# Fewer top-k blocks a unit, GpSimd's work split and placed behind the normalisations, other order and own banks at the end

**Profile.** How to read it: one execution, slowest core, us unless ns; L and a number is a source line. 1 busy time by engine, 2 the same in 40 slices (tenths; PEclk the granted TensorE clock), 3 DMA queues, 4 the chain that set the end, 5 groups by cost and what they waited for, 6 DMA issues and landing times.

```text
span 704.7 us, 17014 instructions
## 1 busy us (share of the span) xinstructions
PE 559.2 (79%) x3380; PEld 424.8 (60%) x3380; DVE 612.1 (87%) x5377; ACT 439.9 (62%) x1438; POOL 420.7 (60%) x1001
## 2 busy tenths in 40 slices
PE   8999995998978979897887898788976898875023
PEld 5787774776656667675565676566655665643022
DVE  3426799499999799999999899998995799999983
ACT  4247775775857677677486878747754676553041
POOL 2013443667575676776675967585665565867375
PEclk9769996899989899899799999979998897676655
DMA  6000010001001010010001010100100000000000
GB/s 139 1 18 19 21 30 17 1 22 27 16 19 29 18 28 18 19 28 9 22 18 30 18 30 18 29 18 17 30 17 13 7 18 7 1 13 1 13 1 26
DMA packets 23396, 14.54 MB, mean 21 GB/s; under 512 B 12682, under 2 KB 22972, under 8 KB 23228
## 3 DMA queue, kind: packets, MB, share of 16 engines
q1 hardware_dynamic: 23148, 13.19, 7.5%
q10 hardware_dynamic: 144, 0.26, 0.2%
HBM read 7.59 MB, written 3.01 MB: 15 GB/s over the span
## 4 chain that ended last, share of the span: by engine, by line
DVE 57%; PE 21%; POOL 9%; issue 7%; ACT 5%; POOLq 0%; DVEq 0%; ACTq 0%
DVE sims L884 15%; DVE best L882 10%; DVE best L887 10%; DVE left L909 6%; DVE left L904 6%; PE ps L570 3%; DVE top L907 3%; PE ps L484 3%; PE ps L506 3%; DVE top L902 3%; DVE negm L916 3%; POOL cand L1110 3%; PE ps L433 3%; PE ps L491 2%; POOL wsel L1141 1%
## 5 line engine op out<-in xcount | busy, mean ns | idle before, releaser
L884 DVE MATCH_REPLACE8 sims<-best,sims 128x64 f32<-128x64 f32 x736 | 143.5, 210 | 0.0
L739 ACT ACTIVATE probs<-ps,negm 92x92 f32<-92x92 f32 x512 | 128.6, 340 | 23.5 <-DVE negm L916 23.4
L1110 POOL TENSOR_TENSOR cand<-less 128x32 f32<-128x32 f32 (+5 forms) x506 | 123.9, 283 | 9.5 <-POOL less L1097 8.2
L570 PE MATMUL ps<-w_sim,xn2T 128*128 128x512 f32 x184 | 113.1, 701 | 3.7 <-ACT sims L792 2.6
L916 DVE TENSOR_REDUCE negm<-ps 92x4 f32<-92x368 f32 x128 | 67.5, 529 | 53.4 <-PE ps L484 53.4
L484 PE MATMUL ps<-kT,qT 128*92 128x368 f32 x256 | 112.8, 526 | 0.1
L506 PE MATMUL ps<-vx,probsT 92*92 92x17 f32 x1024 | 104.9, 236 | 0.0
L506 PEld LDWEIGHTS ps<-vx,probsT 92*92 92x92 f32 x1024 | 103.1, 175 | 0.0
L887 DVE MAX8 best<-sims 128x8 f32<-128x64 f32 x736 | 98.0, 211 | 0.0
L882 DVE MAX8 best<-sims 128x8 f32<-128x64 f32 x736 | 97.1, 210 | 0.1
L1077 POOL TENSOR_SCALAR var<-ss 128x1 f32<-128x1 f32 (+2 forms) x64 | 12.1, 190 | 136.2 <-ACT junk L767 73.8
(11 more groups left out here) (123 smaller groups left out, 1182.9 us busy)
## 6 DMA issues: line engine op xcount, KB each, us to landing
xT<-x_dram SPq DMA_DIRECT2D x32, 186.0 KB, 2.6
kT<-k_all SPq DMA_DIRECT2D x240, 11.5 KB, 1.8
out_dram<-out_sb SPq DMA_DIRECT2D x14, 192.0 KB, 2.1
sims<-qkpack_dram SPq DMA_DIRECT2D x1, 768.0 KB
w_tok<-wpack_dram ACTq DMA_DIRECT2D x1, 256.0 KB, 3.5
w_att<-wpack_dram SPq DMA_DIRECT2D x1, 256.0 KB, 6.2
out_dram<-out_sb SPq DMA_DIRECT2D x1, 128.0 KB, 1.8
out_dram<-out_sb SPq DMA_DIRECT2D x2, 64.0 KB, 1.6
```

The costliest lines, as they stand in the source:

```text
L570: mm(FB[:], xn2T[:, xslot(t), :], w_sim[:, k * HALF:(k + 1) * HALF], start=True, stop=True).then_inc(sim_ps, 1)
L739: last = run(probs[j % 2][:, i, :], S[j % 3][0:NP, i * NP:(i + 1) * NP], ACT.Exp, bias=negm[:, j % 8, i:i + 1])
L884: last = dve.match_replace(out=src, in_to_replace=best[:, at, p, h, 0:8], in_values=src, imm_value=TAKEN)
L1110: last = tt(dst, sx, sy, ALU.add)
```

**Timings so far.**

- median of three runs: 702.59 us
- profiled execution, its own time: 706.56 us
- its span: 704.7 us
- DVE busy: 612.1 us (87%), of it row maxima (L916) 67.5 us
- PE (TensorE) busy: 559.2 us (79%)
- ACT (ScalarE) busy: 439.9 us (62%)
- POOL (GpSimd) busy: 420.7 us (60%)
- mean granted TensorE clock: 0.855

**Task.**

```python
h = tok(x, W, b)                                   # [64, 92, 128], patches of 16 x 32, stride 8
h = h + attn(layernorm(h), Wq, bq, ...)            # 8 heads of 16
h = h + ffn(layernorm(h), W_q, keys, down, up)

def ffn(x, W_q, keys, down_embed, up_embed):
    q = (x @ W_q).reshape(b, n, 2, HEADS, DIM_KEY).transpose(2, 0, 1, 3, 4)
    sim = jnp.einsum('pbnhd,hkpd->pbnhk', q, keys)
    sx, ix = jax.lax.top_k(sim[0], TOPK)
    sy, iy = jax.lax.top_k(sim[1], TOPK)
    all_scores = (sx[..., :, None] + sy[..., None, :]).reshape(b, n, HEADS, TOPK * TOPK)
    scores, pk_idx = jax.lax.top_k(all_scores, TOPK)
    w_down = down_embed[pk_idx]
    w_up = up_embed[pk_idx]
    h = gelu(jnp.einsum('bnd,bnhkd->bnhk', x, w_down))
    h = jax.nn.softmax(scores, axis=-1) * h
    return jnp.einsum('bnhk,bnhkd->bnd', h, w_up)
```

**Patch.**

- `plan_blocks` deals 614 blocks over 120 units and slots instead of 115 (5.12 instead of 5.34 a unit), and a tile's first block may stand one slot earlier.
- GpSimd's `sums`, `denominators`, `select`, `weights` and `weigh` each get a position of their own (`pool_positions`), one chunk at most in a position, and for most of the kernel only at positions 2, 3, 7 and 0 of the 8 of a group. Before, `denominators` and `select` stood together, and so did `weights` and `weigh`, at any position. ScalarE's exponentials and the reciprocals on DVE move along.
- At the end the last tile uses banks of its own (W0, S0) for the transpose and the output; the residual product comes first in every `late_out`; the denominators of the last but one set are summed on DVE (`single_den`); those of the last are taken ahead of its last block (`last_den`); the last exponential of ScalarE stands ahead of an earlier copy.
- `probs_T` waits in the other order; `FILLED` is 0, so its `keep_warm` does nothing.

```diff
--- before.py
+++ after.py
@@ -36,7 +36,7 @@
 XS, XSETS = 2, 6
 XRING, HRING, GRING = 4, 4, 5
 DVE_FRONT, DVE_COPY, DVE_NORM, DVE_TAIL, DVE_PT = 2, 3, 3, 1, 5
-EARLY_FRONTS, FOLD = 2, 0
+EARLY_FRONTS, FOLD, FILLED = 2, 0, 0
 
 
 TOK, CENTER, XNT, K, Q, V = range(6)
@@ -79,12 +79,12 @@
 
 def plan_blocks():
 
-    done = [(SIM_POS[t, 1] + (1 if t == 0 else 3)) // 2 for t in range(NT)]
+    done = [(SIM_POS[t, 1] + 1) // 2 for t in range(NT)]
     order = ["first"] * 6 + ["second"] * 8
     todo = [(what, 0, i) for what, i in zip(order, [*range(6), *range(8)])] + [("first", 1, i) for i in range(6)]
     for t in range(2, NT):
         todo += [("first", t, i) for i in range(6)] + [("second", t - 1, i) for i in range(8)]
-    rate = (len(todo) - 22) / (LAST_UNIT + 3 - EARLY_SLOTS)
+    rate = (len(todo) - 22) / (LAST_UNIT + 8 - EARLY_SLOTS)
     ended, j, credit = {}, 0, 0.0
     while len(BLOCKS) < len(todo):
         credit = min(credit + (EARLY_RATE if j < EARLY_SLOTS else rate), 8.0)
@@ -120,10 +120,32 @@
     return min(j for j in DVE_UNTIL if DVE_UNTIL[j] > i)
 
 
-CAND_EXP_AT = {2 * slot_after("first", t, 5) + (8 if t < NT - 2 else 3): t for t in range(NT)}
-TOP_EXP_AT = {2 * slot_after("second", tiles[-1], 5) + 5: k for k, tiles in enumerate(LATE[:-1])}
-INVERT_DEN_AT = {slot_after("second", tiles[-1], 5) + 4: k for k, tiles in enumerate(LATE[:-2])}
-WEIGHTS_AT = {2 * slot_after("second", tiles[-1], 5) + 14: k for k, tiles in enumerate(LATE[:-2])}
+def pool_positions():
+
+    used, at = set(), {}
+
+    def take(what, i, pos):
+        while pos in used or (16 < pos < 8 * GROUPS + 12 and pos % 8 not in (2, 3, 7, 0)):
+            pos += 1
+        used.add(pos)
+        at[pos] = (what, i)
+        return pos
+
+    wish = [(2 * slot_after("first", t, 5) + (4 if t < 2 else 6), "sums", t) for t in range(NT)]
+    for k, tiles in enumerate(LATE[:-2]):
+        j = slot_after("second", tiles[-1], 5)
+        after = 2 * j + 10 if k < len(LATE) - 3 else 2 * slot_after("first", NT - 1, 5) + 7
+        wish += [(2 * j + 9, "den", k), (after, "select", k), (2 * j + 16, "weights", k), (2 * j + 17, "weigh", k)]
+    pos = {}
+    for at_least, what, i in sorted(wish):
+        pos[what, i] = take(what, i, at_least)
+    return at, pos
+
+
+POOL_AT, POOL_POS = pool_positions()
+CAND_EXP_AT = {POOL_POS["sums", t] + 3: t for t in range(NT)}
+TOP_EXP_AT = {2 * slot_after("second", tiles[-1], 5) + 6: k for k, tiles in enumerate(LATE[:-1])}
+INVERT_DEN_AT = {max(slot_after("second", tiles[-1], 5) + 5, (POOL_POS["den", k] + 1) // 2): k for k, tiles in enumerate(LATE[:-2])}
 
 
 def late_positions():
@@ -140,7 +162,7 @@
     for k, tiles in enumerate(LATE):
         wish.append((max(tail_pos(SET_OF[tiles[-1]], XN2T) + 1, 46), 0, "down", k))
         if k < len(LATE) - 2:
-            wish.append((2 * slot_after("second", tiles[-1], 5) + 17, 1, "uT", k))
+            wish.append((POOL_POS["weigh", k] + 2, 1, "uT", k))
     for at_least, _, what, k in sorted(wish):
         at[take(at_least)] = (what, k)
         if what == "uT":
@@ -149,9 +171,7 @@
 
 
 LATE_AT = late_positions()
-SUMS_AT = {2 * slot_after("first", t, 5) + (4 if t < 2 else 5): t for t in range(NT)}
-DEN_AT = {2 * slot_after("second", tiles[-1], 5) + 7: k for k, tiles in enumerate(LATE[:-2])}
-LAST_POS = max(max(LATE_AT) + 2, 2 * END + 2)
+LAST_POS = max(max(LATE_AT) + 2, 2 * END + 2, max(POOL_AT), max(CAND_EXP_AT))
 
 
 def late_end(t):
@@ -485,8 +505,10 @@
                    start=True, stop=True).then_inc(s_ps, 1)
 
             def probs_T(j):
+                wait(pe, pT_ready, j)
+                if j < FILLED:
+                    keep_warm(PT, 256)
                 pe.wait_ge(exp_ready, j + 1)
-                wait(pe, pT_ready, j)
                 for i in range(4):
                     last = tr(PT[0:NP, i * NP:(i + 1) * NP], probs[j % 2][:, i, :], ident[0:NP, 0:NP])
                 last.then_inc(pT_ps, 1)
@@ -575,23 +597,29 @@
                 mm(bank[:, 0:columns], warm[:, 0:128], warm[:, 0:columns], start=True, stop=True)
 
             def late_uT(k):
-                tiles = LATE[k]
-                if tiles[-1] == NT - 1:
+                tiles, last_tile = LATE[k], LATE[k][-1] == NT - 1
+                if last_tile:
                     pe.wait_ge(last_u, 1)
                 else:
                     pe.wait_ge(u_ready, k + 1)
                 if k == 0:
                     pe.wait_ge(u_zeroed, 1)
+                bank_of = W0 if last_tile else W1
                 for i, t in enumerate(tiles):
-                    last = tr(W1[:, i * 128:(i + 1) * 128], u[:, t % NS, :], ident[:])
+                    last = tr(bank_of[:, i * 128:(i + 1) * 128], u[:, t % NS, :], ident[:])
                 last.then_inc(uT_ps, 1)
 
             def late_out(k):
-                pe.wait_ge(uT_ready, k + 1)
+                last_tile = LATE[k][-1] == NT - 1
+                if not last_tile:
+                    pe.wait_ge(uT_ready, k + 1)
                 for i, t in enumerate(LATE[k]):
-                    at = W1[:, i * DM:(i + 1) * DM]
-                    mm(at, uT[:, i, :], w_up[:], start=True, stop=False)
-                    last = mm(at, h2T[:, tile(t)], ident[:], start=False, stop=True)
+                    at = (S0 if last_tile else W1)[:, i * DM:(i + 1) * DM]
+                    mm(at, h2T[:, tile(t)], ident[:], start=True, stop=False)
+                    if last_tile:
+                        late_uT(k)
+                        pe.wait_ge(uT_ready, k + 1)
+                    last = mm(at, uT[:, i, :], w_up[:], start=False, stop=True)
                 last.then_inc(out_ps, 1)
 
             def fold_keys(part):
@@ -671,10 +699,10 @@
                 if FOLD <= j < FOLD + 4:
                     fold_keys(j - FOLD)
             pe.wait_ge(gel_ready, len(LATE))
-            for k in (len(LATE) - 2, len(LATE) - 1):
-                pe.wait_ge(out_ready, k)
-                late_uT(k)
-                late_out(k)
+            pe.wait_ge(out_ready, len(LATE) - 2)
+            late_uT(len(LATE) - 2)
+            late_out(len(LATE) - 2)
+            late_out(len(LATE) - 1)
 
         @block.scalar
         def _(act):
@@ -804,14 +832,14 @@
             def late_uT(k):
                 n = len(LATE[k])
                 act.wait_ge(uT_ps, k + 1)
-                run(uT[:, 0:n, :], W1[:, 0:n * 128].rearrange("p (t d) -> p t d", d=128),
+                run(uT[:, 0:n, :], (W0 if LATE[k][-1] == NT - 1 else W1)[:, 0:n * 128].rearrange("p (t d) -> p t d", d=128),
                     ACT.Copy).then_inc(uT_ready, 1)
 
             def late_out(k):
                 n = len(LATE[k])
                 act.wait_ge(out_ps, k + 1)
                 wait(act, stored[k % 2], 16 * (k // 2))
-                run(out_sb[k % 2][:, 0:n, :], W1[:, 0:n * DM].rearrange("p (t d) -> p t d", d=DM),
+                run(out_sb[k % 2][:, 0:n, :], (S0 if LATE[k][-1] == NT - 1 else W1)[:, 0:n * DM].rearrange("p (t d) -> p t d", d=DM),
                     ACT.Copy).then_inc(out_ready, 1)
 
             act.dma_start(w_tok[:], wpack[:, C_TOK:C_ATT].rearrange("p (c d) -> p c d", c=NCH)).then_inc(tok_loaded, 16)
@@ -851,6 +879,8 @@
                         if what == "down":
                             gelu(k)
                         if what == "uT":
+                            if k == len(LATE) - 3:
+                                exp_top(len(LATE) - 1)
                             late_uT(k)
                         if what == "out":
                             late_out(k)
@@ -858,7 +888,6 @@
                         exp_cand(CAND_EXP_AT[pos])
                     if pos in TOP_EXP_AT:
                         exp_top(TOP_EXP_AT[pos])
-            exp_top(len(LATE) - 1)
             for k in (len(LATE) - 2, len(LATE) - 1):
                 late_uT(k)
                 late_out(k)
@@ -928,14 +957,26 @@
                 wait(dve, wchain, 5 * late_end(LATE[k][-1] - NS))
                 dve.reciprocal(rden[:, at, :], den[:, at, :]).then_inc(rden_ready, 1)
 
-            def last_weigh(t):
-                tt, at, k = nc.vector.tensor_tensor, t % NS, LATE_OF[t]
+            def single_den(k):
+
+                at = LATE[k][0] % NS
+                dve.wait_ge(top_exp, k + 1)
+                dve.tensor_reduce(den[:, at, :], expt[:, at], AX_X, ALU.add).then_inc(den_ready, 1)
+                dve.wait_ge(den_ready, k + 1)
+                dve.reciprocal(rden[:, at, :], den[:, at, :]).then_inc(rden_ready, 1)
+
+            def last_den(t):
+                at, k = t % NS, LATE_OF[t]
                 dve.wait_ge(top_exp, k + 1)
                 dve.tensor_reduce(den[:, at, :], expt[:, at], AX_X, ALU.add).then_inc(last_chain, 1)
                 dve.wait_ge(last_chain, 1)
                 dve.reciprocal(rden[:, at, :], den[:, at, :]).then_inc(last_chain, 1)
                 dve.wait_ge(last_chain, 2)
```

(32 more changed lines are left out.)

**Predicted.** The prediction took VectorE (DVE) to bound the kernel, so that only its 92.6 us of idle time could shrink. It summed 14 + 2 - 7 + 4.5 = 13.5 us off 702.6, so 689 us, range 677 to 701.

**After the run.** New time over old: 0.971, so faster.

The changed kernel takes 682.54 us (median of four runs, 681.13 to 687.5) against 702.61 us: ratio 0.971, 95% interval 0.965 to 0.977. The forecast was 689 us.

What follows compares the result with a forecast made beforehand.

Steps and rivals of the forecast that it cites:

- 14 us from splitting GpSimd's work: Middle, 100 to 600 us: chunks split, each behind a normalisation, give back about half of DVE's 32.3 us idle: 14 us.
- 2 us from the earlier first block: Early stage, first 100 us: blocks that may start a slot earlier give some 2 us.
- 7 us for the thinner units: Some 112 units: each loses about 0.2 us of DVE work, which becomes idle time where TensorE or GpSimd paces; 7 us charged.
- 4.5 us at the end: Last 25 us: reordered denominators remove about 2.5 us, own banks with residual product first about 2 us; sum about 4.5 us.
- the bound: Whole kernel: DVE, busy 612.1 of 704.7 us, bounds it; the change acts only through its 92.6 us idle.
- the prediction's mechanism: At 530 us: GpSimd's sums and 2.71 us selection precede the layer norm; TensorE waits 5.61 us, DVE 7.62 us for scores.
- Its way to the other side: Thinner units leave pace to TensorE's side, stalls stay, 25 us of blocks postponed: about 712 us; slower by over 1% 0.08.

**Why the prediction was right in its total and wrong in its parts.**

The forecast was 689 us, made of 14 us from splitting GpSimd's work, 2 us from the earlier first block, minus 7 us for the thinner units, and 4.5 us at the end. The kernel went from 702.6 to 682.5 us (ratio 0.971, 0.965 to 0.977). The direction, the bound and the range held. Of the four terms one had the wrong sign, two brought nothing that can be measured on top of the rest, and the fourth, 2 us in the early stage, was there but was lost again later when that part stood alone.

**Main cause of the gain: the new plan of top-k blocks.** Made alone, as two changed lines of `plan_blocks`, it took 0.976 (0.968 to 0.984) of the time before; the whole change on the same chip took 0.979 (0.971 to 0.987). The old plan deals 5.34 blocks a unit, runs ahead of the tiles, resets its credit and leaves units empty: five between units 18 and 125. There DVE has only two row maxima one behind the other and waits for scores. At those five places it waited 2.31, 4.89, 5.14, 2.49 and 7.62 us, together 22.5 of the 32.3 us that it was idle from 95 us to the last row maximum. Between units 17 and 125 the new plan leaves one unit empty and falls short of five blocks a unit by 17 in all instead of 38; the idle time of that stretch is 23.5 us with the plan alone and 22.5 us in the whole change. The cleanest pair of traces, with the same granted clock of 1.00 in the first 95 us, is the new end with the old plan (699.33 us, span 693.9) against the new end with the new plan (683.48 us, span 678.1). Of the 15.8 us between the spans, 3.4 us are idle time of DVE before 95 us, 10.0 us idle time up to the last row maximum, 0.6 us behind it, and the rest busy time.

**The plan is not the only way to that gain.** These are DVE's idle times from 95 us to the last row maximum, with the ratio to the time before:

| plan of blocks | GpSimd's chunks at their old places | GpSimd's new positions and the new end |
|---|---|---|
| old (empty units 17, 26, 27, 47, 83, 111) | 32.3 us, 1.000 | 33.1 us, 1.012 |
| first block a slot earlier (empty 25, 26, 46, 82, 110) | 39.5 us, 1.012 | 24.8 us, 0.982 |
| thinner (empty 17, 27) | 25.6 us, 0.990 | not run |
| both (empty 26) | 23.5 us, 0.976 | 22.5 us, 0.971 and 0.979 |

So the new positions cost on the old plan, gain about 3% on the one that is only a slot earlier, and bring nothing measurable on the new one. Nor do empty units by themselves make the idle time: five of them stand in the plan that idles 24.8 us. With the old plan and the new positions the waits at three of the five places above were none, 0.46 and 3.68 us instead of 5.14, 2.49 and 7.62 us; at the first two they stayed (2.52 and 4.88 us). At those three the wait needed both, a unit without blocks and scores that come late; the new plan takes away the first, GpSimd's positions all or part of the second. Why the new positions are worth so much only when the plan starts a slot earlier is open.

**That DVE bounds the kernel and the change acts only through its idle time** held: DVE was busy for 612.1 us before and 614.5 after, and idle for 92.6 and 71.1.

**The step that failed first: half of the middle's idle time put down to GpSimd's long chunks.** The prediction read one wait of 7.62 us for scores, saw GpSimd's 2.71 us selection and a late layer norm ahead of it, and took that for the cause of half the idle time. It did not ask why DVE had nothing else to do there: that wait stands at an empty unit. With GpSimd's chunks put back in the changed kernel it still took 0.981 (0.976 to 0.986) of the time before. With the new positions and the new end, but the old plan, it took 1.012 (1.007 to 1.017), while the new end alone took 0.9996 (0.9945 to 1.0047), so the positions make the old plan slower. The mechanism was real: DVE's wait for scores, 53.4 us before, was 30.6 us with positions and end under the old plan, and the plan's 37.9 us fell to 25.9 us in the whole change. But a wait was traded for another. The `sums` of pairs now come later in GpSimd's order, and DVE waits for them for 17.4 us instead of 3.2 us. At one such place in the kernel after GpSimd ran `weights`, `weigh` and a layer norm from 145.9 us on and began the sums only at 153.6 us (the lines are GpSimd's last sum and DVE's first block of the second top-k behind it):

```profile
157.00 0.32 POOL L1153 TENSOR_TENSOR left<-less 128x64 f32<-128x64 f32 x1
...
157.47 0.74 DVE L931 MAX8 top<-cand 128x8 f32<-128x20 f32 x8 [6.05 <-POOL left L1153]
```

**The step with the wrong sign: 7 us charged for thinner units.** The prediction took blocks taken out of full units for time lost there. Dealing thinner alone made the kernel before faster, 0.990 (0.987 to 0.993). In a run of full units DVE is the bound (busy for 50.00 of the 50 us from 150 to 200 in the kernel before), so a block taken out of one shortens it, and it is done in one that had been short or empty: the plan with the thinner deal alone has two empty units from 17 to 125 instead of six, and DVE's idle time from 95 us to the last row maximum fell from 32.3 to 25.6 us. A list of the blocks in each unit shows this, and the prediction did not draw it up. Its way to the other side, 25 us of merely postponed blocks, was also reckoned too high: 0.22 blocks in each of 112 units at 0.85 us are 21 us.

**2 us for the earlier first block in the early stage** were there: of two kernels with the new positions and end that differ in this line alone, and start at the same clock (0.98), the one with it idled 33.8 us before 95 us and the other 37.2 us. But by itself it made the kernel slower, 1.012 (1.006 to 1.018), with 39.5 us of idle in the middle instead of 32.3. Together with the thinner deal it is worth about 1.4% (0.976 against 0.990), and the changed kernel with the faster deal put back took 0.982 (0.979 to 0.985), against 1.012 with both lines of the plan put back. So the earlier block pays where the deal is thin, or where GpSimd's positions and the end are new. Where it costs with neither, the trace shows extra waits of DVE for scores, of 2.55, 1.97 and 1.67 us, 41 us apart. Ahead of each GpSimd runs `weights` and `weigh` for 5.8 to 5.9 us before a layer norm, and TensorE waits 4.19, 4.26 and 4.27 us for it. That is the prediction's mechanism, at places where the kernel before had no such wait; with GpSimd's new positions (and the new end) under the same plan these waits are gone.

**4.5 us at the end** was too much. The new end alone measured no difference (its interval spans 3.8 us less to 3.3 us more), and its profiled stretch behind the last row maximum was 1.8 us shorter (91.3 against 93.1 us). DVE's idle time there did fall, by 4.0 us, but its busy time rose by 2.2 us. DVE's last chain of small products now runs beside GpSimd's selection, and a product of 0.57 us took 1.29 us in the kernel after:

```profile
674.86 1.29 DVE L984 TENSOR_TENSOR lnorm<-lsel,rscaled 128x400 f32<-128x400 f32 x1
```

```profile
674.35 1.36 POOL L1184 TENSOR_TENSOR wsel<-expc,left 128x400 f32<-128x400 f32 x1
```

GpSimd's last product ended at 679.3 us, after DVE's at 678.5 us: in the changed kernel its chain is the longer one, and what DVE saves beyond that is not seen. The 2 us that own banks and the residual product ahead were to save behind the last product were not there: from that product to the end of the span it is 6.3 us (685.6 - 679.3), and was 5.9 us before (704.7 - 698.8).

The errors offset one another. GpSimd's positions and the end together were to bring 18.5 us and brought nothing that can be measured on top of the plan (0.979 with them, 0.976 without; the two intervals leave room for about 1% either way). The plan was to cost 5 us and brought about 17 (0.024 x 699 us). A total that comes true does not show that its terms do.

**What to carry to other kernels.**

Where one engine's work is dealt out to time slots ahead of time, list the load of every slot and lay the waits of the trace beside it: an empty slot bares another engine's lateness and looks in the trace like a wait for that engine alone. A plan that deals faster than its inputs become ready makes such holes, and a lower rate can be faster because it fills them. The wait can be taken away at either end, and what one remedy is worth depends on whether the other is in place: measure each part with and without the others. Of an engine's chunks that are moved to fixed positions ask both who waits for what they delay and who waits for them.

**What the runs showed of the hardware.**

DVE and GpSimd slow one another at products of two SBUF operands. DVE's second 400-element product took 0.57 us in the kernel before and 1.29 us in the kernel after, where it began while GpSimd's selection was running (674.35 to 675.71 us) and ended 0.44 us behind it; the selection itself took 1.36 instead of 1.03 us. The Trainium skill, in "SBUF — State Buffer", section "SBUF: two separate sides", says that the two engines share a pair of ports under an exclusive lock, that a DVE operation with two SBUF inputs competes for it with a GpSimd operation that reads SBUF, and that the loser blocks for the whole instruction; the trace agrees, with 1.29 against 0.57 us.

The start of the same work differs between the profiled executions. From 20 to 50 us TensorE's granted clock was 0.66 in that of the kernel before (a mix of its two levels, 1.2 and 2.4 GHz), 1.00 in that of the new end alone (the upper level all through) and 0.94 in that of the thinner deal alone, though TensorE was busy for nearly all of it in each. The thinner deal changes nothing in the program before unit 20 (windows, columns as above, in this order):

```profile
20.00:50.00 30.00, 28.90 (x151) 24.66 (x151) 9.86 (x23) 8.28 (x38) 2.88 (x8) 0.66 0.04 10
```

```profile
20.00:50.00 30.00, 28.36 (x217) 23.36 (x216) 14.51 (x49) 15.76 (x62) 4.11 (x9) 1.00 0.06 13
```

```profile
20.00:50.00 30.00, 28.84 (x211) 24.17 (x212) 12.78 (x41) 15.02 (x60) 4.10 (x9) 0.94 0.05 13
```

151, 217 and 211 matmuls were done in those 30 us. DVE's first block of the second top-k began at 68.3, 59.4 and 60.0 us. Whether this goes by execution or by kernel is not shown: the two profiled executions of the changed kernel had the same clock there (0.72) and began that block at 67.1 and 66.9 us. Spans of single profiles of these kernels can therefore not be compared to within some microseconds; idle times of stretches past the start are the safer measure.
